# A sixth buffer for gathered rows, and nine copy chunks held until the last two gathers have landed

**Profiler page.** The page is one execution under the profiler, slowest core; times in us unless marked ns, Lnnn a source line. Parts: engine busy times, 40 slices in busy tenths (PEclk is TensorE's granted clock), DMA queues, the critical chain, the costliest instruction groups (busy, mean ns, idle before and its releaser), DMA issues. The chain is left out here.

```text
span 258.1 us, 2465 instructions
## 1 busy us (share of the span) xinstructions
PE 159.5 (62%) x780; PEld 105.1 (41%) x780; DVE 145.1 (56%) x339; ACT 148.2 (57%) x195; POOL 80.5 (31%) x94
## 2 busy tenths in 40 slices
PE   0011314617548876986987698959879705657760
PEld 0010112515434745745464557526557305434430
DVE  3974889798498379768937863590273300030320
ACT  2861999988677768987966793551442003241310
POOL 0051463933920931581193129310300100060101
PEclk9999999999999657757575555577568665997998
DMA  7999999999989999999999999999999999769303
GB/s 263 427 426 427 427 427 409 413 395 440 476 357 479 390 382 456 397 428 420 436 437 380 444 457 354 303 372 375 358 367 364 380 356 364 307 221 424 137 41 163
DMA packets 7932, 95.98 MB, mean 372 GB/s; under 512 B 1136, under 2 KB 1136, under 8 KB 2160
## 3 DMA queue, kind: packets, MB, share of 16 engines
q1 hardware_dynamic: 5328, 76.96, 74.4%
q0 software_dynamic: 2592, 18.88, 18.6%
HBM read 86.39 MB, written 47.19 MB: 518 GB/s over the span
## 5 line engine op out<-in xcount | busy, mean ns | idle before, releaser
L318 ACT ACTIVATE junk<-x,neg_first 128x1536 uint8<-128x1536 f32 x48 | 75.1, 1565 | 18.6 <-DVE neg_first L409 9.7
L398 DVE TENSOR_REDUCE pooled<-x 128x96 f32<-128x1536 f32 x34 | 58.3, 1740 | 18.2 <-DMA x<-in_x 17.8
L492 DVE SCALAR_TENSOR_TENSOR sel<-pairs,coef,sel 128x1024 f32<-128x1024 f32 x18 | 22.6, 1279 | 54.7 <-PE pairs L648 54.7
L342 ACT ACTIVATE sel_t<-pairs,shift,rstd 128x1024 f32<-128x1024 f32 (+7 forms) x32 | 24.6, 828 | 38.9 <-PE pairs L617 38.7
L617 PE MATMUL pairs<-small,sel 128*128 128x128 f32 x144 | 28.7, 370 | 13.7 <-DMA sel<-in_patches,index 10.5
L286 POOL TENSOR_TENSOR sum<-x 128x768 f32<-128x768 f32 x14 | 25.3, 1809 | 36.4 <-issue 28.8
L617 PEld LDWEIGHTS pairs<-small,sel 128*128 128x128 f32 x144 | 25.1, 202 | 24.3 <-DMA sel<-in_patches,index 12.5
L451 DVE SCALAR_TENSOR_TENSOR beaten<-score,small,order 128x576 uint8<-128x576 f32 (+1 forms) x40 | 31.7, 814 | 0.3
L627 PE MATMUL hid<-sel_t,small 128*64 128x256 f32 x144 | 27.0, 541 | 6.4 <-ACT sel_t L342 6.4
L648 PE MATMUL pairs<-w,h 64*128 64x512 f32 x72 | 28.6, 887 | 0.0
L255 POOL DMA_INDIRECT sel<-in_patches,index x9 | 9.1, 1009 | 52.5 <-DMA out_x<-sel,index 41.2
(11 more groups left out here) (68 smaller groups left out, 185.0 us busy)
## 6 DMA issues: line engine op xcount, KB each, us to landing
out_x<-in_patches SPq DMA_DIRECT2D x24, 1536.0 KB, 62.4
x<-in_x SPq DMA_DIRECT2D x21, 1536.0 KB, 41.4
x<-in_x SPq DMA_DIRECT2D x6, 768.0 KB, 7.9
sel<-in_wide SPq DMA_DIRECT2D x1, 768.0 KB, 13.5
small<-in_small SPq DMA_DIRECT2D x1, 656.0 KB, 12.1
sel<-in_patches,index POOLq DMA_INDIRECT x9, 12.7
out_x<-sel,index POOLq DMA_INDIRECT x9, 10.2
```

What stands on the lines that cost most here:

```text
L318: nc.scalar.activation(junk[:, p % 2, :], X[n % SLOTS][:, p * PC_PIX:(p + 1) * PC_PIX], ACT.Square, bias=neg_first[:, n % 2:n % 2 + 1], ac ...
L342: done = nc.scalar.activation(sel_t[:, :, :, j, part].rearrange("c r i s -> c i r s"), pairs[:, j, :, :].rearrange("c i (r s) -> c i r s", ...
L398: nc.vector.tensor_reduce(pooled[:, n % 2, p * PC_P:(p + 1) * PC_P].rearrange("c (g w) -> c g w", w=GH), X[n % SLOTS][:, p * PC_PIX:(p + 1 ...
L492: nc.vector.scalar_tensor_tensor(out=v, in0=pairs[:, j], scalar=coef[:, m:m + 1], in1=v, op0=ALU.mult, op1=ALU.add).then_inc(refined, 1)
```

**Timings so far.**

| what | before |
|---|---|
| time, median of 3 runs | 259.96 us (258.48 to 260.64) |
| the profiled execution: its time / its span | 259.93 us / 258.1 us |
| busy: PE, ACT, DVE, POOL | 62%, 57%, 56%, 31% of the span |
| DMA moved | 95.98 MB, mean 372 GB/s |
| SyncE's queue / GpSimd's queue | 76.96 MB / 18.88 MB |
| copy chunks | 24 of 1536 KB, median 62.4 us from issue to landing |
| image loads | 21 of 1536 KB, median 41.4 us |
| gathers / scatters | 9 and 9, median 12.7 us / 10.2 us |
| share of the last chain: DMA of a gather | 13% |

**Task.**

```python
xn = group_norm(x, groups=32)                       # over 4 channels x 96 x 96
pooled = mean of xn over 4x4 patches                # 576 patches of an image
scores = sigmoid(conv1x1(silu(bn(conv1x1(pooled))))) 
top_vals, top_idx = top_k(scores, 144)              # a quarter of the patches
y = pixel_unshuffle(patches of xn at top_idx, 2)    # 512 channels x 2 x 2
y = silu(bn(conv1x1(y)))                            # 64 hidden channels
y = silu(bn(depthwise3x3(y)))
y = bn(conv1x1(y))                                  # back to 512 channels
out = x + (pixel_shuffle(y, 2) * top_vals at top_idx, zero elsewhere)
```

**Change tried.** There are six `sel` buffers where there were five. The constants of the expert, which share the last `sel` buffer early in the kernel, move with it. The scratch tile `beaten` is dropped, and its values, which nobody reads, go to bytes of `onehot`. SyncE waits for the last two gathers (tiles 7 and 8) before it issues the last nine copy chunks, those of images 5, 6 and 7.

```diff
--- before.py
+++ after.py
@@ -35,7 +35,8 @@
 NH = NP // 2
 TILE = 128
 TILES = B * TOPK // TILE
-SELS = 5
+SELS = 6
+HELD = 9
 DVE_PIECES, POOL_PIECES = (1, 2, 3), (4, 5)
 RANKED, EXPERT = 1, 3
 
@@ -103,7 +104,6 @@
         r1 = sb("r1", [C, NH])
         score = sb("score", [C, 2, NP])
         order = sb("order", [RB, RB * (NRB - 1) + NP], BF16)
-        beaten = sb("beaten", [RB, NRB, NP], mybir.dt.uint8)
         rank = sb("rank", [RB, NRB])
         far = sb("far", [RB, NRB])
         place = sb("place", [RB, NRB])
@@ -235,6 +235,9 @@
                     if q != 1:
                         copy_chunk(*next(copies))
             for n, q in copies:
+                if CHUNKS * n + q == CHUNKS * B - HELD:
+                    sp.wait_ge(gathered[B - 1], 16)
+                    sp.wait_ge(gathered[B], 16)
                 copy_chunk(n, q)
             for n in range(B):
                 for q in range(CHUNKS):
@@ -449,7 +452,7 @@
                     start, p = RB * g, min(RB, NP - RB * g)
                     at = RB * (NRB - 1) - start
                     done = nc.vector.scalar_tensor_tensor(
-                        out=beaten[0:p, g, :], in0=score[0:p, n % 2, :],
+                        out=onehot[0:p, g, 0:NP // 4].bitcast(mybir.dt.uint8), in0=score[0:p, n % 2, :],
                         scalar=ids[0:p, n, g, 1:2], in1=order[0:p, at:at + NP],
                         op0=ALU.subtract, op1=ALU.is_gt, accum_out=rank[0:p, g:g + 1])
                 if some[-1] == NRB - 1:
```

**Forecast.** DMA engines were taken as the limit. Gathers in at about 208 us, copies 43 to 45 us to about 252, last scatters some 8 to near 260, plus 1.8 between span and time: about 261.5 us, within 255 to 267.

**After the run.** Run time went up by 2.7%.

| what | before | after |
|---|---|---|
| time, median of 10 runs each | 259.77 us | 265.79 us (264.56 to 268.49) |
| ratio, with 95% interval | | 1.0268 (1.0222 to 1.0314) |
| span of the profiled execution | 258.1 us | 266.0 us (its time 267.77) |
| DMA moved | 95.98 MB, mean 372 GB/s | 95.98 MB, mean 361 GB/s |
| last refinement of tile 8 ends | 252.25 us | 240.52 us |

What follows compares the result with a forecast made beforehand.

Steps and rivals of the forecast that it cites:

- The last index does not come earlier: Before the last gathers: index ready only at 198.71 us, independent of copies; both gathers issue at about 200, land about 208.
- The engines drain and stand partly idle: Before the release at about 208 us: DMA engines drained at an estimated 180 us, then partly idle some 25 us.
- The copies take 43 to 45 us: From 208 us: nine copies and two scatters mixed in, 16.3 MB at 362 to 383 GB/s, ending about 252.
- The last two scatters take 8 us: At the end: last scatters wait for image 7's copies, 4.5 us landing plus a second behind; span ends near 260.
- What the gathers gain is "some 30 us": Last two gathers: some 30 us gained, taken back by the copies' later start; last scatters then bound to copies.

**Why the prediction was right, and where it was off.**

The time after, 265.8 us, lay in the forecast range of 255 to 267, above the likeliest 261.5. The forecast gave "within 1%" and "slower by over 1%" the same chance, 0.38; the kernel was 2.7% slower. Its mechanism, late copies that carry the last two scatters to the end, is what the traces show; two sizes and one reading of the kernel before were off.

**The main cause.** Nine copy chunks, 14.2 MB, were held until the last two gathers had landed at 208.1 us, but the copies that were not held had landed by about 174 us. From 173 to 208 us the DMA engines moved only 6.2 MB, and from 188 to 198 us 4 GB/s, where the kernel before moved 355. The held work then lay on the path to the end: copies landed at 256.9, and the last two scatters, which must follow them, were issued at 257.7 and 259.0, where the last one had gone at 252.5. Holding five chunks instead of nine, with the same release, filled that stretch (356 GB/s from 188 to 198 us), and the kernel took 248.5 us, 4.3% less than the kernel before. Keeping all nine but releasing them when the gather of tile 6 had landed, at 184.3 us, took 256.8 us. Holding seven took 258.2 us, a ratio of 0.990, between the two. So the number held and the moment of release, not the order of copies and last scatters, set the result: that order was the same in all of these.

**The last index does not come earlier.** The forecast said that both last gathers go out at about 200 us whatever the copies do, and land at about 208. They went out at 198.6 and 199.9 and landed by 208.1. Right. The index was written at 197.8 instead of 198.7.

**The engines drain and stand partly idle.** The forecast put the drain at about 180 us, without a row to work it out from, and the partly idle time at some 25 us. The copy queue was empty some 6 us earlier: from 173 to 208 us SyncE's queue moved 0.05 MB, so the engines were partly idle for some 35 us, busy only with gathers and scatters (340 GB/s from 184 to 188 us, next to nothing from 188 to 198). The sum of the forecast did not use this time. But it holds the answer to how many chunks to hold: at the 355 GB/s of the kernel before, 35 us would carry 12.4 MB, some 6.3 MB more than they did, which is an estimate of four chunks. Five held instead of nine is four fewer, and was the fastest kernel that was run.

**The copies take 43 to 45 us.** This is the term that was mis-sized. The sum used 362 to 383 GB/s, rates of stretches in which a long queue lay behind every transfer. The path from release to the last landing took 48.8 us. It carried 16.9 MB and not 16.3, as the end of a third scatter, issued at 201.1 us and landed at 210.6, ran among the copies too; and it carried them at 346 GB/s. Each chunk more or less cost 4.75 us where 362 GB/s gives 4.3. These 4 to 6 us are most of what separates the forecast's 261.5 from the 265.8. The Trainium skill, in "DMA: Bandwidth & Descriptors", section "Issuing engines are not separate DMA queues", says that transfers run on the same 16 engines and interleave whoever starts them. The traces agree: from 208 to 257 us SyncE's queue moved 14.16 MB and GpSimd's 2.76 MB, so the chunks cannot be priced alone. Why the rate was lower than the 355 to 371 GB/s of the full queue was not isolated; the DMA share of the last 5 us before 257 was 0.73, so part of it is an end at which not all engines had work left.

**The last two scatters take 8 us.** From the landing of the last copy at 256.9 to the end of the span at 266.0 is 9.1 us, 0.8 of them before the first of the two scatters is issued. Right within about 1 us.

**What the gathers gain is "some 30 us".** This reading was wrong, though the sum did not rest on it. GpSimd waited 17.1 and 24.1 us for free buffers, and the forecast took the last scatters to be bound to these late gathers. In the kernel before they were not. TensorE's first work on tiles 6, 7 and 8 there (L617; the bracket is the idle time before it and what ended it):

```profile
215.14 3.54 PE L617 MATMUL pairs<-small,sel 128*128 128x128 f32 x16 [9.81 <-DMA sel<-in_patches,index]
...
227.76 1.97 PE L617 MATMUL pairs<-small,sel 128*128 128x128 f32 x16 [0.68 <-DMA sel<-in_patches,index]
...
240.46 2.19 PE L617 MATMUL pairs<-small,sel 128*128 128x128 f32 x16 [0.39 <-DVE sel L492]
```

TensorE started tile 6 at 215.1 us, when its gather had landed after 33.5 us. Tile 7 followed after 0.68 us of idle time, its gather having landed just in time at 227.7, and tile 8 after 0.39 us, its gather having landed at 232.7, 7.8 us before it was wanted. Other buffers had nothing to gain there. With the sixth buffer alone the kernel took 258.9 us, a ratio of 0.9986; with the hold alone and five buffers, 265.8 us, as with both. What the hold did bring was a gather of tile 6 that landed in 6.9 us and no longer kept TensorE waiting, so that tile 8 was refined 11.7 us earlier. The last gather landed 24.6 us earlier (208.1 against 232.7), of which 7.8 had been slack. The late copies spent that gain, and 6.5 us more until the last scatter.

**What to carry to other kernels.**

Holding back bulk transfers so that a few urgent ones land fast pays only as far as the rest of the queue still covers the time until the release: find the time at which the transfers that are not held run out, and hold fewer as long as the engines stand idle between then and the release. Here four chunks more or less (6.3 MB) were 17 us, from 2.7% slower to 4.3% faster. A long wait for a buffer is not a cost by itself; look at whether the consumer, when it comes to that tile, starts at once. And an urgent transfer that is issued earlier into a full queue may hardly land earlier: with the sixth buffer alone the last gather was issued 25 us earlier and landed 2.7 us earlier.

**What the runs showed of the hardware.**

A gather of about 1 MB took 33.5 us while copies were queued (37.3 us with the sixth buffer alone, from 178.15 to the start of TensorE's work on it at 215.48), and 8.2 us on the drained queue. The Trainium skill, "DMA: Bandwidth & Descriptors", section "Queues, rings and completion order", says that an engine takes turns between its queues, one packet from each. The trace agrees for this gather. From 181 to 215 us of the kernel before, in which this gather ran, the queues moved (packets, MB, share of the 16 engines; q1 is SyncE's, q0 GpSimd's):

```profile
q1 hardware_dynamic: 314, 10.32, 83.1%
q0 software_dynamic: 312, 2.18, 17.8%
```

The packets are equal in number and not in size: 32.9 KB on the copies' queue, 7.0 KB on GpSimd's. So GpSimd's queue got 64 GB/s of 368. That is 2.1 MB in 33.5 us, two gathers' worth, and the gather shared it with a scatter issued 1.3 us behind it, which took 42.4 us, and with one issued earlier that landed at 200.2 us. With the sixth buffer alone the counts from 178 to 215 us were 336 and 335. They are not equal in every stretch: with nine chunks released one gather earlier they were 194 and 146 from 196 to 218 us. The size of the packets must be read from the stretch itself; over the whole run SyncE's queue averaged 14.4 KB (76.96 MB in 5328 packets), and with that the same rule would give GpSimd's queue about a third of the rate, where it got 17%.
